# First layer: the product of masked scores and values in two column halves of 64 queries each

## The edit

The product of the masked scores and the values is issued twice, once for queries 0 to 63 and once for queries 64 to 127. Each half loads 64 columns of PT as weights, streams the same 128 x 65 values, and writes its 64 partitions of the same bank. Nothing else changes: order of steps, waits, masks and banks are the same. The number of instructions of this line doubles.

```diff
                     for h in range(2):
                         ready(("sc", p, h))
                         for j in range(4):
-                            ins = pe.matmul(ps[h][:, j * W:(j + 1) * W], PT[:, (2 * p + h) % 4, j, :], V[:, s % 2, 8 * half + 2 * j + h, :], start=False, stop=True, skip_group_check=True)
+                            for u in range(2):
+                                own = slice(u * (P // 2), (u + 1) * (P // 2))
+                                ins = pe.matmul(ps[h][own, j * W:(j + 1) * W], PT[:, (2 * p + h) % 4, j, own], V[:, s % 2, 8 * half + 2 * j + h, :], start=False, stop=True, skip_group_check=True)
                         fill(st + (h,), ins)
```

## The program it belongs to

```python
def _linear_attention(x, Wq, Wk, Wv, Wo):          # H = 16 heads, DH = DV = 64
    Q = _phi((x @ Wq).reshape(b, t, H, DH)).transpose(0, 2, 1, 3)
    K = _phi((x @ Wk).reshape(b, t, H, DH)).transpose(0, 2, 1, 3)
    V = (x @ Wv).reshape(b, t, H, DV).transpose(0, 2, 1, 3)
    KV = jnp.einsum('bhti,bhtj->bhtij', K, V)
    S = jnp.cumsum(KV, axis=2)
    z = jnp.cumsum(K, axis=2)
    num = jnp.einsum('bhti,bhtij->bhtj', Q, S)
    den = jnp.maximum(jnp.einsum('bhti,bhti->bht', Q, z), EPS_DEN)[..., None]
    out = (num / den).transpose(0, 2, 1, 3).reshape(b, t, H * DV)
    return out @ Wo
```

## Where the time went without the edit

| what | value |
|---|---|
| profiled execution, device time | 2645.92 us |
| its span in the trace | 2644.1 us |
| PE busy over the span | 2438.0 us (92%), 21124 matmuls |
| DVE busy over the span | 1810.7 us (68%) |
| stretch 200 to 1300 us (1100 us): PE busy | 1093.09 us |
| the same stretch: PEld busy | 923.59 us |
| the same stretch: DVE busy | 798.35 us |
| the same stretch: ACT busy | 516.47 us |
| the same stretch: granted TensorE clock | 1.00 |
| all of L786 over the span, PE busy | 257.0 us, 2048 instructions |

### Its profile

How to read it: one execution, slowest core, us unless ns; L and a number is a source line. 1 busy time by engine, 2 the same in 40 slices (tenths; PEclk the granted TensorE clock), 3 DMA queues, 4 the chain that set the end, 5 groups by cost and what they waited for, 6 DMA issues and landing times. The chain is left out here.

```text
span 2644.1 us, 59208 instructions
## 1 busy us (share of the span) xinstructions
PE 2438.0 (92%) x21124; PEld 1934.3 (73%) x21124; DVE 1810.7 (68%) x6019; ACT 1301.9 (49%) x2642; POOL 504.7 (19%) x694
## 2 busy tenths in 40 slices
PE   6999999999999999999997698888899988698998
PEld 5888888888888888888886455555456666577776
DVE  5567676767677767776766677777875537454677
ACT  4444454454444544454452466666566654354443
POOL 1000000000000000000000111111076416775451
PEclk8999999999999999999998899999999999899999
DMA  3000000000000000000010000000025672677421
GB/s 99 23 5 24 27 28 1 28 28 28 1 27 27 28 2 27 28 28 1 28 38 5 0 5 9 10 9 9 9 72 157 179 203 60 172 217 211 109 54 29
DMA packets 167532, 135.32 MB, mean 51 GB/s; under 512 B 18752, under 2 KB 156608, under 8 KB 165696
## 3 DMA queue, kind: packets, MB, share of 16 engines
q1 hardware_dynamic: 150928, 104.88, 13.8%
q0 software_dynamic: 12288, 25.19, 3.2%
q10 hardware_dynamic: 4016, 1.38, 0.2%
HBM read 91.54 MB, written 58.72 MB: 57 GB/s over the span
## 5 line engine op out<-in xcount | busy, mean ns | idle before, releaser
L380 ACT ACTIVATE region<-bank 128x512 f32<-128x512 f32 x128 | 77.3, 604 | 367.6 <-PE bank L803 367.6
L786 PE MATMUL bank<-V,PT 128*128 128x65 f32 x2048 | 257.0, 279 | 0.0
L1582 DVE TENSOR_REDUCE b_MX<-bank 128x1 f32<-128x512 f32 (+3 forms) x304 | 194.4, 655 | 76.5 <-PE bank L1725 42.7
L786 PEld LDWEIGHTS bank<-V,PT 128*128 128x128 f32 x2048 | 239.2, 192 | 8.8
L1321 ACT ACTIVATE b_PTb<-bank,b_scal 128x512 f32<-128x512 f32 x288 | 185.5, 688 | 91.6 <-PE bank L1753 50.2
L355 ACT ACTIVATE tmp<-bank 128x512 f32<-128x512 f32 x256 | 161.5, 653 | 126.4 <-PE bank L742 125.9
L317 POOL TENSOR_TENSOR hlo<-hT,hhi 128x512 fp32r<-128x512 f32 x16 | 23.8, 1487 | 912.2 <-ACTq L346 912.2
L1224 POOL DMA_INDIRECT sorted_in<-region,b_POS x192 | 185.2, 965 | 57.6 <-issue 57.0
L605 DVE TENSOR_TENSOR PT<-bank,mask 128x512 f32<-128x512 f32 x256 | 163.9, 681 | 18.7 <-PE bank L769 18.7
L1352 ACT ACTIVATE b_Pb<-bank,b_nb 128x512 f32<-128x512 f32 x128 | 86.7, 682 | 174.6 <-DVE b_nb L1644 170.2
L781 PEld LDWEIGHTS bank<-S,QT 64*128 64x128 f32 x2048 | 124.9, 187 | 50.7 <-issue 50.7
(11 more groups left out here) (254 smaller groups left out, 5965.9 us busy)
## 6 DMA issues: line engine op xcount, KB each, us to landing
region<-c_leaves SPq DMA_DIRECT2D x288, 97.0 KB
sorted_in<-c_zero SPq DMA_DIRECT2D x96, 192.0 KB, 3.5
region<-sorted_in SPq DMA_DIRECT2D x72, 256.0 KB, 3.8
sorted_out<-region SPq DMA_DIRECT2D x72, 256.0 KB, 2.9
xl<-L_attn_x SPq DMA_DIRECT2D x16, 256.0 KB, 3.2
x_mid<-region SPq DMA_DIRECT2D x16, 256.0 KB, 2.8
b_X<-x_mid SPq DMA_DIRECT2D x8, 512.0 KB, 3.8
out<-b_O SPq DMA_DIRECT2D x16, 256.0 KB, 2.6
```

What stands on the lines that cost most here:

```text
L786: ins = pe.matmul(ps[h][:, j * W:(j + 1) * W], PT[:, (2 * p + h) % 4, j, :], V[:, s % 2, 8 * half + 2 * j + h, :], start=False, stop=True, ...
L1582: freed(st, dve.tensor_reduce(mine[:, part, h:h + heads], ps, AX.X, ALU.max))
```

## A guess before measuring

TensorE was taken to bound the first layer. A gain of 0.69 us in each of 128 steps, 88 us, less about 9 us for waits, gave 2645.4 - 79 = 2566 us, range 2551 to 2594 us.

## On the chip

Run time went down by 3.1%.

The changed kernel takes 2561.34 us (median of four runs, 2559.96 to 2563.07) against 2645.2 us: the ratio is 0.969, with a 95% interval of 0.9667 to 0.9712, or 83.9 us. The forecast was 2566 us, in a range of 2551 to 2594 us. The profiled execution took 2563.07 us, and its span is 2561.3 us.

The account below looks back on a forecast made before the run.

Parts of the forecast that it names:

- What set the pace: First layer: TensorE sets the pace, busy 1093.09 of 1100 us, so time this product occupies there lies on the critical path.
- The mechanism: Masked-score product on TensorE: narrow halves writing different partitions overlap like the state update's, 43 against 125 ns each.
- The way in which the kernel would have become slower: Product on TensorE: halves do not overlap, each holding it like a wide one; about 2892 us, chance of slower 0.03.
- The gain of a step: First-layer product on TensorE: 1.93 us falls to 2 x 0.62 = 1.24 us, gaining 0.69 us a step, 88 us in all.
- What is given back: First layer: where VectorE lags, TensorE begins to wait for masks or free banks, costing about 9 us of the gain.
- VectorE's share of busy time: VectorE in the first layer: forecast to rise from 73% busy to near 78%.

## Review

### Why the prediction was right in its time, and wrong in two of its terms

**What set the pace: right.** The forecast said that TensorE bounds the first layer, because in 1000 us it waited for other engines only 6.6 us, and that what the product occupies on it lies on the path to the end. The first layer's last product starts 85.1 us earlier, and the time behind it is 2.3 us longer: the whole gain was made in the first layer, where this product is the only thing that was changed.

**The mechanism: right, and shown.** The main cause of the 83.9 us is that the two column halves run side by side. With the same 32 narrow instructions a step but both halves sent to the same 64 output partitions, the kernel took 2640.56 us, beside 2644.38 us before and 2561.34 us with the halves in different partitions. A half by itself starts one instruction every 58 ns and two halves together start two in 58 ns, where a wide one started every 112 ns. Halving the width of the weights halves the spacing but doubles the count, which wins nothing; the second half costs nothing only because it runs beside the first. The Trainium skill says the same in "TensorEngine Tiling (Array Packing)", Key Properties: different tiles can load weights and multiply in parallel. The starts in pairs 6 ns apart agree. The runs themselves vary only the output partitions; that these stand for columns of TensorE is a reading of them. The way in which the kernel would have become slower, halves that each hold TensorE as long as a wide product (2892 us), did not occur: even with both halves in the same partitions a half held it for 58 ns.

**The gain of a step: mis-sized.** It was forecast as 0.69 us a step, 88 us in all, by doubling the 0.62 us that 16 narrow instructions of the state update took. It measured 1.0 us a step (2.55 to 1.55 us for product and state update), 128 us in all. The 0.62 us held costs that come once for a run of narrow instructions, however long: the first pair was 108 ns and not 58 ns ahead of the second, and the last pair 151 ns ahead of the next line. Doubling counted them twice; 16 pairs at 58 ns and 50 ns for the first make 0.98 us, not 1.24 us. Also the change from wide to narrow between the product and the state update went away: 205 ns from the last wide start to the first narrow one before, 51 ns between the two lines now. The same section of the Trainium skill says that a change of tiling mode drains TensorE; the 205 ns in place of 112 ns agree with that.

**What is given back: mis-sized as well.** About 9 us were taken off for waits on VectorE; about 44 us were lost, 43 of them in the first layer (128 less 85.1). The engine named was right. TensorE's waits for VectorE rose from 6.6 to 28.2 us in 1000 us, and its idle time up to the last product rose by 32 us, from 29.6 to 61.3 us. With VectorE masking the scores of only one head in four, 280 ns in place of 681 ns for a mask, the changed kernel took 2532.24 us and the kernel before 2641.18 us, a distance of 109 us where full masks leave 83.9 us. So 25 of the 44 us are shown to be VectorE's by removal. Some 19 us remain by the medians, 21 us in the profiled executions. Of these, 15 us lie in the first layer: with the light masks TensorE is idle there 11 us longer in the changed kernel than in the one before, and the waits that show in 1000 us are for VectorE in both (12.4 and 7.2 us), half of those in the changed kernel for its normalisation. No run removed that work, so this part is read from the trace and not shown by removal. The other 6 us lie behind the last product; their cause stays open. VectorE's share of busy time was forecast well (near 78%, measured 77%), but a share says little of waits: the largest of the new ones, 8.1 us in 1000 us, stands in front of the transposes that follow the changed product and the state update, where TensorE became faster.

The two misses, 40 us too little gained and 35 us too little given back, nearly cancel, and the time came out 5 us from the forecast. The sum was better than its parts.

### What to carry to other kernels

Where a product streams few columns against 128 columns of weights, look at the spacing of the starts: if it follows the weights and not the stream, two column halves that write different partitions may run side by side, and the order should alternate them (2561 us alternating, 2584 us with one half of a bank after the other). When a row of the trace is scaled to another count, take the spacing inside the run and add what comes once at its ends, for doubling the whole counts the ends twice. And when the bounding engine gets a tenth faster, ask which engine it will meet next: here three quarters busy was enough to take back a third of the gain.

### What the runs showed of the hardware

Narrow instructions can start out of program order, and here it seems to be those of different column halves that do. With all first halves of a bank ahead of all second halves, an instruction of the state update started at 714.79 us, ahead of one of the product that stands before it in the program and started at 714.84 us. Each column half looks like a stream of its own with one start every 58 ns; the trace does not name the half of an instruction, so this is a reading of the starts. It fits what that run measured: it kept 62 of the 84 us (2646.76 to 2584.43 us), although neighbours in the program shared their columns.
